# Queries of one attention block, turned for two heads at once and placed by transfers within SBUF

### Which function is being tuned?

```python
x = x + 0.5 * _L0_ffn_ref(_layernorm(x), ...)      # 2 shared and 16 routed experts, top 2
x = x + _L0_attn_ref(_layernorm(x), ...)           # the part that is changed
x = x + 0.5 * _L0_ffn_ref(_layernorm(x), ...)      # the same experts again

# _L0_attn_ref: S = 1024, 16 heads, d_model 256, d_latent 64, D_H 128, D_HR 64
c_Q = x @ W_DQ.T
q_C = (c_Q @ W_UQ.T)                                # per head
q_R = rope(c_Q @ W_QR.T, pos)                       # per head, 64 rotary dimensions
q = concatenate([q_C, q_R])
c_KV = x @ W_DKV.T
k = concatenate([c_KV @ W_UK.T, rope(x @ W_KR.T, pos)])   # the rotary part is shared by all heads
scores = clip(q @ k.T, -80, 80), causal mask, softmax(scores / sqrt(192)) @ v @ W_O.T
```

### What does the change do?

- From the second pair on, the rotary sum (`rotary`), the high parts and the low parts are made on whole units of 128 rows, so for both heads at once: per half, one sum, two copies on ACT (`turned_high`, `latent_high`) and two subtractions on DVE (`turned_low`, `latent_low`). SyncE then issues four transfers per half (`place`), each 64 partitions x 2 x 512 elements (256 KB), from SBUF to SBUF, which put each head's rows into `q`. PE waits for them (`placed`) where it waited for `ql_done`. The first pair is made as before.
- The order of the units and of the DVE work in the slots changes with it.
- Steps with 256 or 128 columns (`narrow`) make the scores of both heads in one matmul per term, with both heads in one PSUM bank.
- The projection for the queries is no longer made a third time for a second copy of 64 rows (`project` has two groups, not three; `cq` is cut from the second).
- `x` comes in 4 transfers of two tiles, not in 8 of one.

```diff
+def narrow(s):
+    return 2 * columns(s)[1] <= HALF
...
-            [("q_hi", [P, 2, 2, S], F32R), ("q_lo", [P, 2, 2, S], F32R),
...
+            [("q", [P, 2, 2, 2, S], F32R),
...
+        latent, turned, qu = both[:, 0:2, :], both[:, 2:4, :], both[:].bitcast(F32)
...
-            for t in range(0, NT, 2):
-                sp.dma_start(x[:, t, :], x_in[t]).then_inc(x_in_s[t], 16)
-            sp.wait_ge(x_in_s[4], 16)
+            for k in range(0, NT // 2, 2):
+                sp.dma_start(x[:, 2 * k:2 * k + 2, :], x_in[:, 2 * k:2 * k + 2, :]).then_inc(x_in_s[k], 16)
+            sp.wait_ge(x_in_s[2], 16)
...
+            def place(p, half, par):
+
+                w = slice(half * HALF, (half + 1) * HALF)
+                sp.wait_ge(turned_lo, 2 * p + half - 1)
+                for h in range(2):
+                    sp.dma_start(q[DL:P, :, par, h, w].bitcast(F32),
+                                 turned[(1 - h) * DL:(2 - h) * DL, :, :].bitcast(F32)
+                                 ).then_inc(placed[half], 16)
+                sp.wait_ge(latent_lo, 2 * p + half - 1)
+                for h in range(2):
+                    sp.dma_start(q[0:DL, :, par, h, w].bitcast(F32),
+                                 latent[h * DL:(h + 1) * DL, :, :].bitcast(F32)).then_inc(placed[half], 16)
+
+            def slot(p, par, s, more):
+                if more and s in (5, 10):
+                    place(p + 1, s // 10, 1 - par)
...
-                    for j, o in enumerate((ps[half][:, 0, :], ps[half][:, 1, :], ps[2][:, half, :])):
-                        if j == 2:
-                            pe.wait_ge(alo_ready, half + 1)
+                    for j in range(2):
+                        o = ps[half][:, j, :]
...
-                    for h in range(2):
-                        ins = three(ps[s % 2][:, h, 0:w], (kk_hi[:, b], kk_lo[:, b]),
-                                    (q_hi[:, par, h, q0:q0 + w], q_lo[:, par, h, q0:q0 + w]), True, True)
+                    if narrow(s):
+                        ins = three(scores_of(s), (kk_hi[:, b], kk_lo[:, b]),
+                                    (q[:, 0, par, :, q0:q0 + w], q[:, 1, par, :, q0:q0 + w]), True, True)
+                    else:
+                        for h in range(2):
+                            ins = three(ps[s % 2][:, h, 0:w], (kk_hi[:, b], kk_lo[:, b]),
+                                        (q[:, 0, par, h, q0:q0 + w], q[:, 1, par, h, q0:q0 + w]), True, True)
...
-                    if more and s == 1:
-                        pe.wait_ge(qs_done, 2 * p + 2)
-                        unit(0, 1 - par, pair_ps[0])
...
                         if s + 2 == NS:
-                            pe.wait_ge(ql_done, 4 * p + 6)
-                        if s + 2 == KB:
-                            pe.wait_ge(ql_done, 4 * p + 4)
+                            pe.wait_ge(placed[0], 64 * p + 64)
+                        if s + 2 == KB and first:
+                            pe.wait_ge(ql_done, 4)
+                        if s + 2 == KB and not first:
+                            pe.wait_ge(placed[1], 64 * p)
...
@@ -628,26 +666,30 @@
                         sums(1, sums_ps[1])
                     if more and s == 0:
                         pe.wait_ge(staged, p + 2)
-                        pe.wait_ge(qn_done, 4 * p + 4)
+                        pe.wait_ge(qs_done, 2 * p + 2)
+                        unit(1, 1 - par, pair_ps[1])
+                    if more and s == 1:
                         if first:
-                            pe.wait_ge(qc_done, 2)
-                        unit(1, 1 - par, pair_ps[1])
-                    if more and s == 2:
-                        pe.wait_ge(qn_done, 4 * p + 6)
+                            pe.wait_ge(qn_done, 4)
+                        else:
+                            pe.wait_ge(latent_lo, 2 * p)
                         unit(2, 1 - par, pair_ps[2])
+                    if more and s == 3:
+                        pe.wait_ge(qc_done, 2 * p + 3)
+                        unit(0, 1 - par, pair_ps[0])
                     if more and s == 4:
-                        pe.wait_ge(qc_done, 2 * p + 3)
+                        pe.wait_ge(qs_done, 2 * p + 3)
                         unit(4, 1 - par, pair_ps[4])
-                    if more and s == 6:
-                        pe.wait_ge(qs_done, 2 * p + 3)
+                    if s == 7:
+                        pe.wait_ge(add_done, added(p, KB - 1))
+                        pe.wait_ge(o_taken, 2 * p + 1)
+                        sums(0, sums_ps[0])
+                    if more and s == 7:
+                        pe.wait_ge(latent_lo, 2 * p + 1)
                         unit(5, 1 - par, pair_ps[5])
                     if more and s == 8:
                         pe.wait_ge(qc_done, 2 * p + 4)
                         unit(3, 1 - par, pair_ps[3])
-                    if s == 7:
-                        pe.wait_ge(add_done, added(p, KB - 1))
-                        pe.wait_ge(o_taken, 2 * p + 1)
-                        sums(0, sums_ps[0])
...
                 def queries_high(half):
-                    sc.wait_ge(proj_done, 3 * half + 3)
-                    nc.scalar.copy(cq[:, half * HALF:(half + 1) * HALF], ps[2][:, half, :]).then_inc(cq_hi_ready, 1)
+                    sc.wait_ge(proj_done, 2 * half + 2)
+                    nc.scalar.copy(cq[0:DL, half * HALF:(half + 1) * HALF], ps[half][0:DL, 1, :]
+                                   ).then_inc(cq_hi_ready, 1)
...
+                def latent_high(p, half, out):
+                    sc.wait_ge(unit_done, 6 * p + 3 * half + 3)
+                    free(p, half)
+                    nc.scalar.copy(latent[:, 0, :], out).then_inc(latent_hi, 1)
+
+                def turned_high(p, half):
+                    sc.wait_ge(turned_done, 2 * p + half - 1)
+                    free(p, half)
+                    nc.scalar.copy(turned[:, 0, :], rc[:]).then_inc(turned_hi, 1)
...
-                    nc.scalar.activation(pr[:, s % NPB, :, 0:w], ps[s % 2][:, :, 0:w], ACT.Exp, scale=SCALE
+                    nc.scalar.activation(pr[:, s % NPB, :, 0:w], scores_of(s), ACT.Exp, scale=SCALE
...
-                    if more and s == 1:
-                        nope(p + 1, 0, pair_ps[0])
-                    if more and s in (4, 10):
-                        j = 0 if s == 4 else 2
-                        high(4 * p + 4 + j, j, 1 - par)
-                        high(4 * p + 5 + j, j + 1, 1 - par)
-                    if more and s == 9:
-                        nope(p + 1, 1, pair_ps[3])
+                    if more and s in (3, 9):
+                        turned_high(p + 1, s // 9)
+                    if more and s in (4, 9):
+                        latent_high(p + 1, s // 9, pair_ps[0 if s == 4 else 3])
...
-                    nc.vector.tensor_tensor(cq[DL:P, w], ps[2][DL:P, half, :], cq[DL:P, w].bitcast(F32), ALU.subtract
+                    nc.vector.tensor_tensor(cq[DL:P, w], ps[half][0:DL, 1, :], cq[0:DL, w].bitcast(F32), ALU.subtract
                                             ).then_inc(cq_ready, 1)
...
+                    if type(p) is not int or p > 0:
+                        nc.vector.tensor_tensor(rc[:], rc[:], rs[:], ALU.add).then_inc(turned_done, 1)
+                        return
                     for h in range(2):
-                        if type(p) is not int or p > 0:
-                            ve.wait_ge(ql_done, 4 * p + 2 * half + h - 3)
...
+                def turned_low(p, half):
+                    ve.wait_ge(turned_hi, 2 * p + half - 1)
+                    nc.vector.tensor_tensor(turned[:, 1, :], rc[:], turned[:, 0, :].bitcast(F32), ALU.subtract
+                                            ).then_inc(turned_lo, 1)
+
+                def latent_low(p, half, out):
+                    ve.wait_ge(latent_hi, 2 * p + half - 1)
+                    nc.vector.tensor_tensor(latent[:, 1, :], out, latent[:, 0, :].bitcast(F32), ALU.subtract
+                                            ).then_inc(latent_lo, 1)
...
-                    if more and s in (2, 6):
+                    if more and s in (1, 6):
                         with_cos(p + 1, s // 6, pair_ps)
-                    if more and s in (4, 8):
+                    if more and s in (2, 8):
                         with_sin(p + 1, s // 8, pair_ps)
                     if s == NS - 1 and type(p) is int and p == NP - 1:
                         normalise(p, 2 * p, 0)
                     if s >= 2:
                         add(p, s - 2)
+                    if more and s in (2, 8):
+                        rotary(p + 1, s // 8)
                     if more and s in (4, 9):
-                        rotary(p + 1, s // 9)
-                    if more and s == 6:
-                        query_low(4 * p + 4, 0, 1 - par)
-                        query_low(4 * p + 5, 1, 1 - par)
-                    if s == 0 and not first:
-                        query_low(4 * p + 2, 2, par)
```

(115 more changed lines are left out.)

### Where does the old version spend its time?

One profiled execution on the slowest core, in us unless ns is written; L12 is line 12 of the kernel. 1 busy time (PEld: TensorE's weight loads), 2 busy tenths in 40 slices (PEclk: granted clock), 3 DMA queues, 4 the chain that ended last, 5 costly groups with the idle time before them and its releaser, 6 DMA issues.

```text
span 508.2 us, 8917 instructions
## 1 busy us (share of the span) xinstructions
PE 492.8 (97%) x2848; PEld 377.8 (74%) x2848; DVE 453.1 (89%) x964; ACT 243.2 (48%) x388; POOL 87.6 (17%) x80
## 2 busy tenths in 40 slices
PE   7999999998999999999999999999999999999996
PEld 6879898987576566656665666665588978999995
DVE  6689989899889989999999999999856789899987
ACT  3373444444766554546564565554401264444442
POOL 1233425391121000000000000000000033435310
PEclk9999999999999999999999999999999999999999
DMA  7932111000000000000000000000210002111002
GB/s 259 421 118 63 41 41 41 0 2 1 1 0 2 1 1 1 1 0 0 0 0 0 0 0 0 0 1 1 84 62 22 1 23 62 43 41 41 0 0 85
DMA packets 9097, 18.56 MB, mean 37 GB/s; under 512 B 1136, under 2 KB 3184, under 8 KB 8944
## 3 DMA queue, kind: packets, MB, share of 16 engines
q1 hardware_dynamic: 8064, 17.17, 9.7%
q10 hardware_dynamic: 1008, 1.07, 0.6%
HBM read 17.19 MB, written 1.05 MB: 36 GB/s over the span
## 4 chain that ended last, share of the span: by engine, by line
PE 57%; DVE 29%; issue 9%; ACT 2%; DVEq 2%; DMA 1%; SPq 0%; ACTq 0%
PE ps L239 15%; PE ps L240 14%; PE ps L241 14%; PE ps L661 6%; DVE psum_acc L1158 5%; PE ps L550 4%; DVE x L1003 3%; DVE qu L1117 3%; DVE q_lo L1123 3%; DVE pr L1137 2%; PE ps L531 2%; PE ps L558 2%; DVE pr L1133 2%; DVE psum_acc L1155 1%; PE ps L439 1%
## 5 line engine op out<-in xcount | busy, mean ns | idle before, releaser
L793 ACT ACTIVATE pr<-ps 128x1024 f32<-128x1024 f32 (+1 forms) x96 | 77.3, 813 | 94.7 <-PE ps L241 94.4
L1003 DVE SCALAR_TENSOR_TENSOR x<-ps,g_now,x 128x256 f32<-128x256 f32 x256 | 106.0, 476 | 13.9 <-PE ps L241 13.6
L325 POOL TENSOR_TENSOR w_hi<-w_raw,ones 128x512 fp32r<-128x512 f32 x28 | 29.7, 1061 | 342.3 <-DVE g L988 266.1
L239 PE MATMUL ps<-w_hi,m_hi 128*128 128x256 f32 x288 | 82.4, 286 | 3.8 <-DVE m_lo L943 3.5
L240 PE MATMUL ps<-w_lo,m_hi 128*128 128x256 f32 x288 | 81.4, 283 | 0.0
L241 PE MATMUL ps<-w_hi,m_lo 128*128 128x256 f32 x288 | 81.3, 282 | 0.0
L550 PE MATMUL ps<-pr,vv 128*64 128x512 f32 (+3 forms) x384 | 73.0, 500 | 1.0 <-DVE pr L1133 0.7
L716 ACT ACTIVATE mm<-ps 128x512 f32<-128x512 f32 x72 | 43.1, 599 | 63.0 <-PE ps L241 59.2
L943 DVE TENSOR_TENSOR m_lo<-mm,m_hi 128x512 fp32r<-128x512 f32 x72 | 66.9, 929 | 6.2 <-ACT m_hi L722 5.3
L239 PE MATMUL ps<-q_hi,kk_hi 128*128 128x512 f32 (+1 forms) x192 | 70.5, 367 | 1.4 <-DVE q_lo L1123 0.7
L722 ACT CAST m_hi<-mm 128x512 fp32r<-128x512 f32 x72 | 44.7, 621 | 54.1 <-PE ps L241 53.8
(11 more groups left out here) (120 smaller groups left out, 747.9 us busy)
## 6 DMA issues: line engine op xcount, KB each, us to landing
w_raw<-in_ffn SPq DMA_DIRECT2D x34, 256.0 KB, 2.6
wo<-in_wo SPq DMA_DIRECT2D x1, 2048.0 KB, 14.0
out<-x SPq DMA_DIRECT2D x8, 128.0 KB, 1.8
x<-in_x ACTq DMA_DIRECT2D x4, 128.0 KB, 3.6
x<-in_x SPq DMA_DIRECT2D x4, 128.0 KB, 3.4
w_raw<-in_ffn ACTq DMA_DIRECT2D x2, 256.0 KB, 3.6
uq<-in_uq SPq DMA_DIRECT2D x1, 512.0 KB, 5.0
uk<-in_uk SPq DMA_DIRECT2D x1, 512.0 KB, 5.8
```

The costliest lines, as they stand in the source:

```text
L239: nc.tensor.matmul(o, ah, bh, start=start, stop=False, skip_group_check=True)
L793: nc.scalar.activation(pr[:, s % NPB, :, 0:w], ps[s % 2][:, :, 0:w], ACT.Exp, scale=SCALE).then_inc(exp_done, 1)
L1003: nc.vector.scalar_tensor_tensor(out=x[:, t, :], in0=unit_out(m, b), scalar=0.5 if j is None else g_now[:, t, j:j + 1], in1=x[:, t, :], op ...
```

### How fast was the old version?

| what | before |
| --- | --- |
| time, median of 3 runs | 510.61 us (509.59 to 510.67) |
| the profiled execution | 510.03 us, its span 508.2 us |
| PE busy | 492.8 us (97%) |
| DVE busy | 453.1 us (89%) |
| ACT busy | 243.2 us (48%) |
| granted TensorE clock | 1.0 of full speed in all slices |
| one load of 256 KB (`w_raw`), issue to landing | 2.6 us, median |
| DMA share in the pairs | 0.00 to 0.01 |

### What happened to the run time?

The edit cost 1.8% of the run time.

The kernel takes 519.37 us (median of 4 runs, 517.31 to 519.74) against 510.64 us: 1.0177 times as long, 95% interval 1.0162 to 1.0191. It is slower by 1.8%, and the forecast was 500.5 us in a range of 495 to 506.5.

A forecast was written before the change was run, and what follows sets the result against it. The prediction took VectorE to bound the pairs. From 510.6 us it took 9.6 for VectorE's lost operations, added 1.5 for new waits and took 2 for the third projection: 500.5 us, range 495 to 506.5.

The forecast's parts named there:

- VectorE sets the pace before: In the pairs before the change, VectorE was taken as the limit, busy 24.63 and 24.53 of 25 us.
- VectorE loses two operations, 1.37 us a pair: Per pair, six VectorE operations on whole units replace eight: 1.37 of 27.62 us saved, 9.6 us over seven pairs.
- Most of that reaches the end, less 1.5 us for new waits: Most of the 9.6 us saved in the pairs shortens the kernel; 1.5 us taken off for waits between engines and transfers.
- The transfers are hidden, 9 us of room against 2.6 us for one load: In the pairs, transfers are issued four to five steps before PE needs them, about 9 us, against 2.6 us a load.
- PE has 24 to 25 us of work, so VectorE stays above it: In a pair, PE's work was estimated from 512-column matmuls 0.23 us apart; it also loses some in narrow steps.
- Without the third projection 2 us are gained ahead of the pairs: Ahead of the pairs, twelve 512-column matmuls go, 2.8 us of PE, about 2 us of it on the path.
- The way to a slower time: In seven pairs, late transfers make PE wait about 1 us at both halves: near 514 us; chance of slower 0.08.

### Why was the prediction wrong?

**The main cause.** The change moved one unit of PE, the two matmuls that VectorE's sine product of the second half reads, from step 6 of a pair to step 7, behind two products with the values and the column sums. That closed a ring of waits which is longer than any engine's work. In every pair VectorE idles 1.9 us until it has the unit. From there VectorE needs 5.4 us to the low part of the turned rows, four transfers need 7.0 us until PE starts on them, and PE works 16.3 us without a gap to the next such unit. The sum of these three, 28.7 us, is the pair: 28.77 us against 27.62 before, 1.15 us more for each. A second way from the late unit to the same place in PE's order, over VectorE alone to a mask for which PE idles 1.25 us, is only 0.2 us shorter, so the late unit and not the transfers is what cost most. With nothing but that unit moved ahead of the values and sums, the kernel took 505.43 us instead of 519.37, and 26.79 us a pair, with VectorE's wait for the unit and PE's for the mask both gone. With one more transfer of 256 KB in each pair, it took 530.46 us and 30.04 us a pair: what lengthens the longer way counts in full.

**VectorE sets the pace before: right.** With the narrow scores shared and the queries as before, which takes work from PE alone, the kernel took 509.73 us against 509.65, and a pair stayed at 27.62 us, 98% of it VectorE's work.

**VectorE loses two operations, 1.37 us a pair: right, a little small.** Its work in a pair fell from 27.15 to 25.6 us, 1.55 us, and the new operations on whole units take 682 to 688 ns each.

**Most of that reaches the end, less 1.5 us for new waits: this step failed.** The 1.5 us, for the whole kernel, were looked for on the way of the queries to PE. The wait that came is VectorE's, for PE's unit: 1.93 us in each pair, 13.5 us over seven. In the order as changed it costs more than the saving, and a pair grew by 1.15 us. The forecast checked that each half has time on its own, and not how the trip from PE's unit over VectorE back to PE's next unit adds up.

**The transfers are hidden, 9 us of room against 2.6 us for one load: failed, at a small cost by itself.** The four of a half are not one load. They were issued within 3 us and together had landed 6.9 us after the first issue, with the DMA engines nearly full; issuing the last two 1.15 us earlier let them land 0.05 us earlier. Nor was the room 9 us: PE was ready for them 6.8 us after the first issue (262.86 to 269.67). PE waits 0.2 us a pair, about 1.5 us over seven pairs.

**PE has 24 to 25 us of work, so VectorE stays above it: mis-sized.** Once that unit is moved ahead, PE is busy all of the time and sets the pair: 27.39 us with separate narrow scores, 26.79 with shared ones. The busy share before (109.99 of 110.49 us) was set aside because ends are modelled, and spacings of long matmuls were counted instead, 0.23 us each, while the first score matmul behind a product with the values takes 0.43 us in the chain of waits after. So with PE's work as it is, at best 27.62 - 26.79 = 0.83 us of a pair could come back, 5.8 us in seven pairs, not 9.6. The Trainium skill, "Trainium Kernel Development and Optimization", section "Best Practices", holds that the distance to the roofline is to be judged by the use of the array and by the weight loads' busy share, not by that of matmuls. Here weight loads were busy 64.43 of 107.15 us, 60%, where PE had no time left; for the room in an order of work, the matmul's own share was the better sign in this case.

**Without the third projection 2 us are gained ahead of the pairs: failed.** The first scores came 2.2 us later (146.86 against 144.68 us). PE had twelve matmuls less and waited instead: 1.2 us for VectorE's low part of `cq`, which is now read from a PSUM bank that the transposes of the last tiles need, and 1.8 us for the low part of `q`. Part of the rest is the clock, below. In the profiled execution with the unit moved ahead, the same stretch ran at full clock, and the first scores began at 144.35 us, 0.3 us ahead of before: PE's projection was not what they waited for.

**The way to a slower time: named, but another one came.** The forecast's was four transfers that land late, with PE waiting about 1 us at both halves of each pair, and 514 us. PE waited for them 0.2 us at one half of a pair; the slower time came from the place of one unit in PE's order, which was not seen.

### What carries over to other kernels?

When an order of work changes, or a producer's output now goes through transfers, add up the whole trip, from the last operation that waits for the consumer to that operation in the next round, and compare it with the busiest engine's work in a round; a short listed wait doesn't show that a transfer is off the path. But look for a second way nearly as long before making the transfer faster: here it would have capped the gain at 0.2 us of 28.8. Price transfers that are issued together as one of their joint size. Before counting a saving on one full engine, look how full the next one is: here VectorE alone set 27.62 us a pair and PE alone 27.39, so each half of the change was worth little without the other. The shared narrow scores by themselves gave nothing, the cheaper queries without them 1.5 us (with the unit ahead), and both together 4.3 us.

### What did the runs show of the hardware?

The granted TensorE clock fell to its lower level (1.2 of 2.4 GHz) for 3.4 us in two places ahead of the pairs of the profiled execution after, and in neither place before. The second, in busy times of the kernel after:

```profile
139.20:140.50 1.30, 1.30 (x5) 1.11 (x5) 1.23 (x4) 0.74 (x2) 0.06 (x1) 0.50 0.05 13
140.50:142.00 1.50, 1.50 (x5) 1.11 (x5) 0.69 (x1) 0.61 (x2) 0.00 (x0) 0.50 0.00 0
```

and the same stretch before:

```profile
139.20:140.50 1.30, 1.30 (x7) 0.85 (x6) 1.30 (x4) 1.18 (x3) 0.00 (x0) 1.00 0.00 0
```

Ahead of it PE had idled 1.3 and 1.2 us; ahead of the other, at 12.7 us, 2.1 us. Six matmuls of the first units took 2.9 us in the stretch shown, against 1.6 before. It does not come each time: with the unit moved ahead PE waited 1.15 us at the same place, the clock stayed at 1.00 in the profiled execution, and spans of that kernel were 501.4 us with a mean clock of 1.000, and 503.6 to 503.8 us at 0.993 to 0.995. The kernel after itself has a span of 515.4 us at a mean clock of 1.000, and 517.2 to 517.8 at 0.993, so about 2 us of its time go with it.
